# Orders of the last layer written anew, a pool wait moved, and squares of two chunks' rows in halves

**Profiler page.** One profiled execution on the slowest core, in us unless ns is written; L12 is line 12 of the kernel. 1 busy time (PEld: TensorE's weight loads), 2 busy tenths in 40 slices (PEclk: granted clock), 3 DMA queues, 4 the chain that ended last, 5 costly groups with the idle time before them and its releaser, 6 DMA issues.

```text
span 267.3 us, 4025 instructions; the slowest of 8 cores (263.7 to 267.3 us)
## 1 busy us (share of the span) xinstructions
PE 256.6 (96%) x1459; PEld 220.0 (82%) x1459; DVE 216.0 (81%) x378; ACT 157.1 (59%) x251; POOL 77.8 (29%) x85
## 2 busy tenths in 40 slices
PE   8969999999999999999999999999999999999991
PEld 3859889888888888888888988887888988988871
DVE  1765999999989899998499979298968274796995
ACT  3866695794669625951389924026365323837773
POOL 5000000577066503579506539000000200311310
PEclk9995999999999999999999999999999999999998
DMA  6999999187692013040000000032000000000124
GB/s 192 248 338 240 322 349 322 55 283 180 223 322 89 0 41 118 0 157 2 1 0 1 2 2 2 0 80 77 4 0 0 2 0 0 2 0 1 40 91 185
DMA packets 10245, 26.55 MB, mean 99 GB/s; under 512 B 1392, under 2 KB 1520, under 8 KB 10224
## 3 DMA queue, kind: packets, MB, share of 16 engines
q1 hardware_dynamic: 10224, 26.29, 31.3%
HBM read 24.18 MB, written 2.10 MB: 98 GB/s over the span
## 4 chain that ended last, share of the span: by engine, by line
PE 62%; DVE 22%; issue 6%; DMA 4%; ACT 3%; SPq 1%; DVEq 0%; ACTq 0%
PE bank L669 17%; PE bank L676 8%; PE bank L1304 8%; PE bank L1306 8%; PE bank L1305 8%; DMA x_ring<-in_x 4%; DVE xn L560 3%; PE bank L673 2%; DVE sq L520 2%; DVE sq L515 2%; DVE xn_lo L566 1%; PE bank L620 1%; DVE over L992 1%; DVE stats L1658 1%; PE bank L863 1%
## 5 line engine op out<-in xcount | busy, mean ns | idle before, releaser
L669 PE MATMUL bank<-xn_lo,xn_hi 128*128 128x512 f32 x256 | 93.9, 399 | 0.0
L676 PE MATMUL bank<-xn_hi 128*128 128x256 f32 x256 | 71.8, 281 | 0.0
L669 PEld LDWEIGHTS bank<-xn_lo,xn_hi 128*128 128x128 f32 x256 | 48.2, 188 | 8.1
L676 PEld LDWEIGHTS bank<-xn_hi 128*128 128x128 f32 x256 | 48.2, 188 | 2.7
L438 ACT ACTIVATE xn_hi<-xn 128x1024 fp32r<-128x1024 f32 x32 | 33.7, 1055 | 21.8 <-DVE xn L560 16.0
L485 POOL TENSOR_TENSOR sq<-sq 128x512 f32<-128x512 f32 x16 | 25.9, 1645 | 59.1 <-ACT sq L421 59.1
L566 DVE TENSOR_TENSOR xn_lo<-xn,xn_hi 128x1024 fp32r<-128x1024 f32 x32 | 40.0, 1263 | 1.1 <-ACT xn_hi L438 1.1
L560 DVE TENSOR_TENSOR xn<-x_ring,bank 128x1024 f32<-128x1024 f32 x32 | 37.9, 1213 | 2.8 <-PE bank L655 2.8
L421 ACT ACTIVATE sq<-x_ring 128x2048 f32<-128x2048 f32 (+1 forms) x17 | 30.5, 1804 | 8.3 <-DMA x_ring<-in_x 5.9
L673 PE MATMUL bank<-xn_hi 128*128 128x256 f32 x64 | 18.0, 281 | 0.0
L1706 DVE TENSOR_TENSOR t_lo<-bank,t_hi 128x512 fp32r<-128x512 f32 x16 | 10.6, 679 | 7.1 <-ACT t_hi L1472 7.1
(11 more groups left out here) (262 smaller groups left out, 623.4 us busy)
## 6 DMA issues: line engine op xcount, KB each, us to landing
x_ring<-in_x SPq DMA_DIRECT2D x32, 512.0 KB, 12.3
x_sb<-in_x_own SPq DMA_DIRECT2D x8, 256.0 KB, 6.9
out<-raw_o SPq DMA_DIRECT2D x8, 256.0 KB, 2.0
raw_l<-in_L_gnn_W_lang SPq DMA_DIRECT2D x4, 256.0 KB, 6.8
raw_v<-in_L_gnn_W_V SPq DMA_DIRECT2D x1, 1024.0 KB, 9.2
raw_o<-in_L_gnn_W_O SPq DMA_DIRECT2D x1, 1024.0 KB, 12.3
raw_g<-in_L_gnn_W_grav SPq DMA_DIRECT2D x1, 1024.0 KB, 5.3
x_next<-in_x_own SPq DMA_DIRECT2D x4, 256.0 KB, 3.6
```

Of the source, the lines that this page charges most:

```text
L669: nc.tensor.matmul(banks[t][:], left, xn_lo[:, s, j, :], start=first and (t > 0 or DIRECT == 0), stop=last_row and t > 0, skip_group_check ...
L676: return nc.tensor.matmul(hh(banks, t).rearrange("p (m n) -> p m n", n=P), left, blocks[:, a:b + 1:b - a, :], start=False, stop=last_row, ...
```

**Starting point.**

| what | value |
|---|---|
| time, median of 3 | 268.65 us (268.51 to 284.89) |
| the profiled execution | 269.37 us, span 267.3 us of its slowest core (6) |
| spans of cores 0 to 7 | 265.9, 265.3, 267.2, 264.7, 263.7, 265.6, 267.3, 264.8 us |
| mean granted clock of cores 0 to 7 | 0.983, 0.989, 0.983, 0.987, 0.996, 0.995, 0.983, 0.992 |
| busy share of the span | PE 96%, DVE 81%, ACT 59%, POOL 29% |
| a 128x512 subtraction on DVE, `t_lo` (mean) | 679 ns |
| reduce of chunk 2 on core 4 (timeline) | at 19.20 us, after 1.46 us idle, 1.05 us long |
| reduce of chunk 6 on cores 6, 2, 0, 3, 4 (timeline) | at 49.54, 49.23, 48.73, 47.32, 46.20 us |

**Computes.**

```python
# x: (64, 128, 512), adj: (128, 128)
# layer 0: graph of 512 nodes from all samples
x_norm = xn / norm(xn, axis=-1)                       # xn = transpose(x, (2, 0, 1))
mean_sim = einsum('nbl,mbl->nm', x_norm, x_norm) / B
A = keep the k = 153 largest off the diagonal of each row
An = dinv[:, None] * A * dinv[None, :]
out = einsum('sd,sbl->dbl', An, xn @ adj) + bias
h = layernorm(x + out)
# layer 1: two kernels per sample (128 x 128 each)
z_l, z_g, v = h @ W_lang.T, h @ W_grav.T, h @ W_V.T
K_l = row_norm(relu(cos(z_l, z_l)) * off_diagonal * adj)
K_g = row_norm(exp(-dist2(z_g, z_g) / 2s^2) * off_diagonal * adj)
K = w * K_l + (1 - w) * K_g
result = layernorm(h + (K @ v) @ W_O.T)
```

**Modification.** Six things. The start's order on TensorE has 16 warming products in place of 19, seven fillers after the first reduce, and the first expand ahead of the second reduce. The squares of the three 4-row chunks are made in halves of two rows, each waiting for its own load. The other lists of the similarity are reordered to match. GpSimd's split of `xw` waits for the first `graph_lo` in place of the summed tiles. In the last layer `k_t` of group 0 stands ahead of `v(0,2)`, group 1's spreads stand behind `v(0,2)` and ahead of `v(0,3)`, `kv(1,1)` stands ahead of `v(1,3)`, and the addition of `h` for sample 2 of group 1 goes from TensorE to VectorE. ScalarE's and VectorE's lists follow.

```diff
-SIM_TENSOR = ("warm19 reduce0 idle2 reduce1 idle2 expand0 idle1 expand1 ml0 ml1 ml2 reduce2 ml3 expand2 reduce3 gram0 "
+SIM_TENSOR = ("warm16 reduce0 idle7 expand0 idle1 reduce1 ml0 expand1 ml1 ml2 reduce2 ml3 expand2 reduce3 gram0 "
...
-SIM_SCALAR = ("square0 square1 wl0 widen0 wl1 widen1 wl2 wl3 hi0 square2 hi1 square3 mlhi0 widen2 mlhi1 mlhi2 square4 "
+SIM_SCALAR = ("square0 square1 widen0 wl0 wl1 wl2 wl3 widen1 hi0 squareh2.0 squareh2.1 hi1 squareh3.0 squareh3.1 mlhi0 "
+              "widen2 mlhi1 squareh4.0 mlhi2 squareh4.1 mlhi3 hi2 widen3 hi3 square5.0 widen4 hi4 square5.1 hi5 hi6 "
...
+        def square_half(k, half):
+            q, at = piece_number(k, 0), FIRST_ROW[k] % RING_ROWS + 2 * half
+            n = [m for m, (of, _, _) in enumerate(LOADS) if of == k][half]
+            act.wait_ge(x_in[n % IN_RING], n // IN_RING * 16 + 16)
...
+            made = nc.scalar.activation(sq[:, q % SQ_SLOTS, 2 * half:2 * half + 2, :], x_ring[:, at:at + 2, :],
+                                        ACT.Square)
+            if half:
+                made.then_inc(squared, 1)
...
             if kind == "xw":
                 pool.wait_ge(product_ready, NUMBER_OF["vo", NT - 1] + 1)
-                pool.wait_ge(tiles_summed, 2)
+                pool.wait_ge(shared["graph_split"], 1)
...
-FIRST_ON_PE = 2
+FIRST_ON_PE = 3
...
-                   ("mirror", 1, 0), ("mirror", 1, 1), ("v", 0, 2), ("k_t", 0, 0), ("v", 0, 3),
-                   ("spread_g", 1, 0), ("spread_l", 1, 0), ("kv", 0, 0), ("kv", 0, 1), ("v", 1, 0), ("kv", 0, 2),
-                   ("v", 1, 1), ("kv", 0, 3), ("k_t", 1, 0), ("v", 1, 2), ("kv", 1, 0), ("v", 1, 3), ("kv", 1, 1),
-                   ("h", 1, 2), ("kv", 1, 2), ("h", 1, 3), ("kv", 1, 3)])
+                   ("mirror", 1, 0), ("mirror", 1, 1), ("k_t", 0, 0), ("v", 0, 2), ("spread_g", 1, 0), ("spread_l", 1, 0),
+                   ("kv", 0, 0), ("kv", 0, 1), ("v", 0, 3), ("kv", 0, 2), ("v", 1, 0),
+                   ("v", 1, 1), ("kv", 0, 3), ("k_t", 1, 0), ("v", 1, 2), ("kv", 1, 0), ("kv", 1, 1),
+                   ("v", 1, 3), ("kv", 1, 2), ("h", 1, 3), ("kv", 1, 3)])
...
             v_high(0, 1)
             norm_root(1)
+            kt_high(0)
             v_high(0, 2)
-            kt_high(0)
+            gauss(1)
+            deviation(1, 0, 0)
+            deviation(1, 0, 1)
             v_high(0, 3)
...
             gather(1, 1, 1)
+            inverse(1, 1, 1)
             v_low(1, 3)
-            gather(1, 1, 1)
+            add_first(1, 2)
             count_row(1, 1, 2)
-            inverse(1, 1, 1)
             gather(1, 1, 2)
             count_last_row()
             inverse(1, 1, 2)
```

More of the change, by code:

```diff
@@ L40 @@
 TAIL_PAIRS = 2
-SIM_TENSOR = ("warm19 reduce0 idle2 reduce1 idle2 expand0 idle1 expand1 ml0 ml1 ml2 reduce2 ml3 expand2 reduce3 gram0 "
[1 row of a table removed]
+SIM_TENSOR = ("warm16 reduce0 idle7 expand0 idle1 reduce1 ml0 expand1 ml1 ml2 reduce2 ml3 expand2 reduce3 gram0 "
[1 row of a table added]
               "gram9 gram10 gram11 gram12 reduce7 gram13 expand7 gram14 gram15 gram16 gram17 gram18 gram19 gram20 "
               "reduce8 gram21 expand8 gram22 gram23 gram24 gram25 gram26 gram27 gram28 gram29")
-SIM_SCALAR = ("square0 square1 wl0 widen0 wl1 widen1 wl2 wl3 hi0 square2 hi1 square3 mlhi0 widen2 mlhi1 mlhi2 square4 "
[4 rows of a table removed]
-SIM_VECTOR = ("one0 one1 invert0 wlow0 invert1 wlow1 scale0 scale1 wlow2 lo0 wlow3 two2 one2 lo1 invert2 two3 one3 "
[6 rows of a table removed]
+SIM_SCALAR = ("square0 square1 widen0 wl0 wl1 wl2 wl3 widen1 hi0 squareh2.0 squareh2.1 hi1 squareh3.0 squareh3.1 mlhi0 "
[4 rows of a table added]
+SIM_VECTOR = ("one0 invert0 one1 wlow0 scale0 invert1 wlow1 wlow2 wlow3 scale1 lo0 two2 one2 lo1 invert2 two3 one3 "
[6 rows of a table added]
 SUMMED_BY_TENSOR = ()
@@ L422, in square @@
                                  ).then_inc(squared, 1)
+        def square_half(k, half):
+            q, at = piece_number(k, 0), FIRST_ROW[k] % RING_ROWS + 2 * half
+            n = [m for m, (of, _, _) in enumerate(LOADS) if of == k][half]
+            act.wait_ge(x_in[n % IN_RING], n // IN_RING * 16 + 16)
+            if q >= SQ_SLOTS:
+                before = PIECES[q - SQ_SLOTS]
+                if before[1] == 0:
+                    act.wait_ge(reduced, before[0] + 1)
+                else:
+                    act.wait_ge(*piece_added(*before))
+            elif q == SQ_SLOTS - 1:
+                act.wait_ge(l_low, NT)
+            made = nc.scalar.activation(sq[:, q % SQ_SLOTS, 2 * half:2 * half + 2, :], x_ring[:, at:at + 2, :],
+                                        ACT.Square)
+            if half:
+                made.then_inc(squared, 1)
         def widen(k):
@@ L475, in _ @@
         nc.scalar.activation(c["root_idle"][:], c["eps"][:], ACT.Sqrt)
-        run(SIM_SCALAR, {"square": square, "widen": widen, "wl": l_part, "mlhi": ml_part, "vh": v_part,
+        run(SIM_SCALAR, {"square": square, "squareh": square_half, "widen": widen, "wl": l_part, "mlhi": ml_part, "vh": v_part,
                          "oh": o_part, "gh": g_part, "exps": exponentials, "hi": hi})
@@ L1560, in _ @@
             norm_root(1)
+            kt_high(0)
             v_high(0, 2)
-            kt_high(0)
+            gauss(1)
+            deviation(1, 0, 0)
+            deviation(1, 0, 1)
             v_high(0, 3)
-            gauss(1)
+            normalise(1, 0, 0)
+            gauss_part(1)
             v_high(1, 0)
-            deviation(1, 0, 0)
-            gauss_part(1)
+            normalise(1, 0, 1)
+            deviation(1, 0, 2)
+            kt_high(1)
             v_high(1, 1)
-            normalise(1, 0, 0)
-            kt_high(1)
-            deviation(1, 0, 1)
+            normalise(1, 0, 2)
+            deviation(1, 0, 3)
+            normalise(1, 0, 3)
             v_high(1, 2)
[L1573 to L1576, removed]
             deviation(1, 1, 0)
-            normalise(1, 0, 3)
-            v_high(1, 3)
             normalise(1, 1, 0)
@@ L1582, in _ @@
             normalise(1, 1, 1)
+            v_high(1, 3)
             deviation(1, 1, 2)
@@ L1869, in _ @@
             v_low(0, 1)
+            kt_low(0)
             v_low(0, 2)
-            kt_low(0)
-            v_low(0, 3)
             kernel_g(1)
             kernel_l(1)
-            residual(1, 0, 0)
+            add_first(0, 0)
+            add_first(0, 1)
+            count_row(1, 0, 0)
+            gather(1, 0, 0)
+            count_row(1, 0, 1)
+            gather(1, 0, 1)
             mask_g(1)
             row_scales(1)
-            add_first(0, 1)
+            v_low(0, 3)
             inverse(1, 0, 0)
+            inverse(1, 0, 1)
+            add_first(0, 2)
             combine(1)
-            count_row(1, 0, 1)
-            add_first(0, 2)
-            gather(1, 0, 1)
-            kt_low(1)
[L1885 to L1890, removed]
+            count_row(1, 0, 2)
+            gather(1, 0, 2)
+            add_first(0, 3)
+            inverse(1, 0, 2)
+            count_row(1, 0, 3)
+            gather(1, 0, 3)
+            kt_low(1)
+            inverse(1, 0, 3)
             add_first(1, 0)
-            gather(1, 0, 3)
             count_row(1, 1, 0)
-            inverse(1, 0, 3)
+            add_first(1, 1)
             gather(1, 1, 0)
-            add_first(1, 1)
+            count_row(1, 1, 1)
             inverse(1, 1, 0)
-            count_row(1, 1, 1)
+            gather(1, 1, 1)
+            inverse(1, 1, 1)
             v_low(1, 3)
-            gather(1, 1, 1)
+            add_first(1, 2)
             count_row(1, 1, 2)
-            inverse(1, 1, 1)
             gather(1, 1, 2)
```

**After the run.** Change in run time: +6.8%.

The changed kernel took 287.23 us, median of 4 (286.04 to 287.86), against 276.77 us of the kernel before, also of 4 (268.51, 268.65, 284.89, 285.24): slower, ratio 1.0684, 95% interval 1.0538 to 1.083. The ratio sets two executions of the changed kernel, in each of which four cores ran at a mean granted clock of 0.88 to 0.89, against the two of the kernel before (268.51 and 268.65) in which no core did.

The account below looks back on a forecast made before the run. TensorE, busy 96% of the span, was taken as the bound, with its earlier start, waits on VectorE's path and last steps' order deciding; 1.4 + 0.5 + 0.4 = 2.3 us off 268.65 gave 266.3 us, range 264.9 to 267.9.

Parts of the forecast that it names:

- 1.4 us at the start: Start of the kernel: halved squares bring the first 4-row reduce earlier and some cores keep their clock; mean gain 1.4 us.
- 0.5 at the graph: Graph: with GpSimd held back, the first two `graph_lo`, 1.22 us each beside a busy GpSimd, get faster; gain 0.5 us.
- 0.4 at the end: Last layer: about 0.9 us of `h` addition leaves TensorE, VectorE gets 0.7 us more; of 0.9 us, 0.4 is left.
- the other side: Loss case: idle over 2 us before the first 4-row reduce, clock falls everywhere, TensorE waits for group 0's matrix; 269.5 us.
- forecast 0.9: Start: square of chunk 2 halved, about 1.0 of 1.92 us left after its landing; first 4-row reduce 0.9 us earlier.
- a shorter wait ahead of that reduce: Start, first 4-row reduce: core 6's 2.33 us idle shrinks to near 1.8, an even chance; kept clock worth 1 to 1.5.
- almost without a gap until the end: From the reduce of chunk 6 on, TensorE is busy almost without a gap, so starting it earlier reaches the end.
- the last value's high part no longer starts 1.9 us after its product: Last layer: the 1.9 us delay between the last value's product and its high part goes; part of the end's 0.4 us.
- the 0.9 of the forecast: Last layer: one addition of `h`, taken as about 0.9 us, leaves TensorE.

**Why the prediction was wrong.**

The prediction was 266.3 us, 264.9 to 267.9, from three gains: 1.4 us at the start, 0.5 at the graph, 0.4 at the end.

**The main cause of the measured outcome is a lowered clock.** In all 13 recorded executions of the changed kernel, two to six cores had a mean granted clock of 0.88 to 0.89; in the two whose traces were taken this is a stretch of 160 us at 0.81. Such a core ends at 284 us where its neighbours end at 265.7: behind a 512-column matmul the next one began after 0.263 us in place of 0.229 (medians of core 4 inside the stretch and of core 0 beside it, 15% more), and TensorE is busy for nearly all of that stretch. The slowest core sets the time, so one such pair makes 287 us. The kernel before has the same stretch, and takes 285 us then. How often it comes differs most between the chips, or the times at which they were used, which these runs can't separate: in the kernel before it was in 13 of 23 executions on one chip, 10 of 11 on a second and 0 of 23 on a third, where the changed kernel with two instructions moved near its end had it in 0 of 12 and took 268.67 us against 269.64. So the 6.8% is not what the change's own steps cost at full clock. Whether the change makes the stretch more frequent stays open. On the first chip the changed kernel had it in 8 of 8 and the new start alone in 7 of 8, both with the sums of chunk 6 late in VectorE's list, but the changed kernel with these sums put back ahead in 2 of 12 and the new last layer alone in 9 of 12. Between the 8 of 8 and the 2 of 12, chance alone gives such a split once in about 2800, if the executions are independent (an estimate from the counts). But on the second chip the kernel before with only these sums late had it in 6 of 7 against its own 10 of 11, a kernel with the new lists and early sums in 3 of 6, and the changed kernel as it is was not run on the third. What brings the stretch about was not found. The step of the prediction that failed first is this clock: the sum started from 268.65 us, and 96% busy TensorE and clocks of 0.98 and more were read off a single profiled execution, while the 284.89 us that stood among the three times of before was passed over; there was no term for it, in the sum or on the other side.

**At full clock the forecast gain wasn't there either.** On the cores that kept their clock the change comes out at 265.5 us (40 cores in 8 executions) against 265.1 on the same chip; with the five executions of the first measurement it is 265.7 (66 cores). Point by point, by the means of the eight cores before and of the six after in the two profiled executions:

- *The start gains 1.4 us, from halved squares of the three 4-row chunks and fewer falls of the clock.* The size was right up to the reduce of chunk 5, which came at 41.9 us in place of 43.2, and the first 4-row reduce came 1.15 us earlier (forecast 0.9). The clock fell to 1.2 GHz in the start on three of eight cores in place of six, but the reason given, a shorter wait ahead of that reduce, isn't borne out: the wait was 0.9 us in the mean in both, core 6 had 0.82 in place of 2.33 and its clock fell all the same, and core 1 had 1.97 and kept its clock. Three of the six falls before had come at 10 to 12 us, ahead of that reduce, and none of the three after did. Then TensorE waited 1.0 us for the expand of chunk 6, against 0.3 us ahead of that chunk's reduce before, because the new list puts the sums and the inverse of that chunk behind two low parts and a scaling on VectorE. The gram products ended 0.65 us earlier; half the gain was given back. The kernel with the new start alone measured 0.6 us at full clock (264.5 against 265.1). The step that failed is "almost without a gap until the end": that was true of the old order of VectorE's list, and the list was rewritten. The prediction says nothing of that part of the list.
- *Holding GpSimd back gives 0.5 us at the graph.* Right: the first two `graph_lo` went from 1.22 to 0.70 us each, and the first graph product began 30.0 us behind the start of the last gram product in place of 30.6. The Trainium skill, "SBUF — State Buffer", section "SBUF: two separate sides", says that VectorE with two SBUF inputs and GpSimd reading SBUF take one shared pair of ports in turn, whole instructions at a time. The trace agrees: on core 0 the first `graph_lo` ran before GpSimd began at 159.85 us and the second was hardly touched, while the third, begun at 160.93, 0.03 us behind a GpSimd subtraction of 1.29 us, took 1.81 us and ended 0.54 us behind that subtraction.
- *The end gains 0.4 us.* Wrong in sign. From the first graph product to the end of the span the changed kernel took 106.45 us in place of 104.8, a loss of 1.7. The step that failed is that "the last value's high part no longer starts 1.9 us after its product": it still did, at 258.10, where its product had made way for the next at 256.24, since ScalarE's new list has it behind two normalisations. With that high part and its low part moved ahead of one sample's scaling, TensorE's wait fell from 1.61 to 0.15 us, the 106.45 us to 105.3, and the span of cores at full clock by about 1.0 us (265.7 to 264.7, and 266.7 to 265.8 in another pair of kernels, both on different chips). The rest, 0.5 us, goes with the addition of `h` and the orders around it. In the kernel so mended the last statistics begin 1.66 us behind the last product's start in place of 0.80, as VectorE has the addition that left TensorE; and TensorE came to that product only 0.2 us earlier than before. By the starts of its products the addition had cost TensorE 0.7 us and not the 0.9 of the forecast (0.45 of its own and 0.22 on the product behind it), and group 1's spreads and the turns took 0.3 us more in their new places. This rest was only read from the traces, not tried alone.

Together 0.65 + 0.55 - 1.7 = -0.5 us: the changed kernel at full clock is half a microsecond slower on these cores, and not 2.3 faster. The way to a loss that the prediction named (clock falling to 1.2 GHz in the start on all cores, a wait for the matrix of group 0) did not happen.

TensorE's new idle time at 57 us isn't needed for the lowered clock: with the time filled by idle products the stretch was in 4 of 6 executions, and in two other profiles, of the kernel with the new start alone and of the kernel before with the sums of chunk 6 late, it had begun at 28 and at 17 us, ahead of that place.

**What to carry to other kernels.**

Where the times of a kernel fall into two groups, 268.5 and 285, a change is judged within a group and by the cores that kept their clock; the kernel before alone gives a median of 284.8 us on one chip and 269.6 on another. When a list of orders is rewritten, each late operation of the last stage is looked up in the new list of the engine that serves it: who stands ahead of it, and when is that one ready. An engine list that is full keeps its waits: putting the sums of one chunk earlier on a busy VectorE moved TensorE's wait to three other places and cost 1.2 us.

**What the hardware showed beyond expectation.**

- A third level of TensorE's granted clock, 0.81, for 160 us at a time (62 to 222, 61 to 221, 28 to 187, 17 to 177 us in four profiles), by whole pairs of neighbouring cores (0 and 1, 2 and 3, 4 and 5, 6 and 7), on up to three pairs at once, in most executions while the other pair of the same die kept a mean clock of 0.97 or more. The Trainium skill, "TensorE: Matmul & The Clock Gate", section "Seeing it yourself", has a peak-current limit of 13/16 of the clock (0.8125) once three cores of a die run dense matmuls, and says that it takes the whole die and holds while the load lasts. The level agrees with this case's 0.81; here it mostly took pairs, ended after 160 us with TensorE as busy as before, and on one chip it was absent from 23 executions with all eight cores busy. That the two are the same limiter no run here shows.
- Single executions went further: 297.51 and 298.31 us, with mean clocks of 0.81 to 0.83 on one or two pairs, and 293.95 us of the kernel before, with 0.84 to 0.85 on one.
- The 1.2 GHz level is a separate matter: core 3 of the changed kernel fell to it at 21 us, after 0.76 us of idle time ahead of the first 4-row reduce, where core 0 had 0.62 and kept its clock, and ended at 267.6 us, the latest of the six cores that never saw 0.81. The length of that idle time doesn't sort the cores: of the same execution core 4 had 1.41 us, core 5 1.08 and core 1 1.97, and all three kept the clock.
